# Decoder layer on one core: cross-attention's TensorE work in twelve stretches a unit, and stacks whose rows are interleaved over the partitions

### What is the reference?

```python
x = layernorm(x + self_attention(x))       # 16 heads of 32, q k v o each W plus a LoRA of rank 16, over 256 rows
x = layernorm(x + cross_attention(x, ctx)) # the 256 rows are the channels, the 512 features the positions:
#   q, k, v = Wq x + bq, Wk ctx + bk, Wv ctx + bv     (256 x 512 each)
#   16 heads of 16 channels; scores 512 x 512 a head and batch, times 16 ** -0.5
#   out = Wo softmax(scores) v + bo
x = layernorm(x + ffn(x))                  # fp8-rounded operands, hidden 2048: gelu(x Wg0) * (x Wg1), then Wl
```

### What does the change do?

Cross-attention: both halves of a projection are issued in one slot; the groups of values stand three and five slots apart by turns; both kinds of work meet in places that lie 2, 3 and 3 slots apart, twelve a unit. There are 16 buffers of probabilities in place of 12, the rest of the places in a unit's schedule moves by some slots, and the stacks' copies are spread over six slots for q and six for k. The stacks' rows are ordered head row by head row, three parts of a row together, so that a copy writes every third partition of 48. Self-attention's stacks are interleaved in the same way over 96 partitions, and its copies stay in one slot. At the start, x is loaded in four pieces after the weights of v and q, and the merges of the weights with their LoRA use other banks and another order. Some buffers of the feed-forward phase move, and one of its steps starts two slots later.

```diff
-    STACK_AT = {"q": S, "k": S + 1}
+    STACK_AT = {"q": (S, S, S), "k": (S + 1, S + 1, S + 1)}
...
-            for r, m in enumerate(parts):
-                sp.dma_start(dst[u % 3][r * SDH:(r + 1) * SDH].bitcast(F32),
-                             part[name + m][:, :].bitcast(F32)).then_inc(s_st[u % 3], 16)
+            sp.dma_start(dst[u % 3][r:3 * SDH:3].bitcast(F32),
+                         part[name + parts[r]][:, :].bitcast(F32)).then_inc(s_st[u % 3], 16)
...
         load_w("v")
-        load_xraw(sp, wait, 0)
-        for n in "qko":
-            load_w(n)
+        load_w("q")
+        for c in range(DC):
+            load_xraw(sp, wait, 0, c)
+        load_w("k")
+        load_w("o")
...
-XPROBS = 12
+XPROBS = 12, 16
...
-    MAX_AT, TURN_AT, EXP_AT = S + 8, 2 * S + 10, 2 * S + 18
+    MAX_AT, TURN_AT, EXP_AT = S + 8, 2 * S + 10, 2 * S + 20
     BATCH = 2 * S
-    OUT_AT = EXP_AT + 19
+    GROUP = 4
+    VALUES_AT = (EXP_AT + 9, EXP_AT + 12)
+    OUT_AT = EXP_AT + 22
...
+    LEAVES = {"q": 3, "k": 6, "v": 3, "o": 3}
+    slot_of = {}
     for u in range(U):
-        part_slots["q", u] = [S * u + 2, S * u + 6]
-        part_slots["k", u] = [S * u + 10, S * u + 14]
+        slot_of["q", u] = S * u + 2
+        slot_of["k", u] = S * u + 10
     for b in range(NB):
-        part_slots["v", b, 0] = [BATCH * b + 26, BATCH * b + 30]
-        part_slots["v", b, 1] = [BATCH * b + 50, BATCH * b + 54]
-        part_slots["o", b, 0] = [BATCH * (b + 2) + 58, BATCH * (b + 2) + 62]
-        part_slots["o", b, 1] = [BATCH * (b + 3) + 18, BATCH * (b + 3) + 22]
+        for t in range(CC):
+            slot_of["v", b, t] = BATCH * b + S * t + 26
+            slot_of["o", b, t] = BATCH * (b + 2) + S * t + 50
...
-            for r, m in enumerate(order):
-                for side in range(2):
-                    row = side * 64 + r * XK
-                    sp.dma_start(dst[u % 3][row:row + XK].bitcast(F32),
-                                 part[name][side * 64:side * 64 + 64, m, :].bitcast(F32))\
-                      .then_inc(s_st[u % 3], 16)
+            rows_of = slice(side * 64 + r, side * 64 + XROWS, 3)
+            sp.dma_start(dst[u % 3][rows_of].bitcast(F32),
+                         part[name][side * 64:side * 64 + 64, order[r], :].bitcast(F32)).then_inc(s_st[u % 3], 16)
...
-            if (un := unit(slot, EXP_AT + 34, 1)):
-                values(un[0], 7)
-            if (un := unit(slot, EXP_AT + 6, S - 7)) and un[1] % 4 == 0:
-                values(un[0], un[1] // 4)
+            for odd in range(2):
+                if (un := unit(slot, VALUES_AT[odd])) and un[1] % (2 * GROUP) == 0:
+                    values(un[0], un[1] // GROUP + odd)
...
-            for job, i in parts_in.get(slot, []):
-                project_part(job, i)
+            for job in jobs_in.get(slot, []):
+                for i in range(2):
+                    project_part(job, i)
```

More of the change, by code:

```diff
@@ L154, in self_attention_phase @@
     MERGE = "vqko"
-    merge_bank = {"v": (3, 4, 5, 6), "q": (0, 1, 2, 7), "k": (3, 4, 5, 6), "o": (3, 4, 5, 6)}
+    merge_bank = {"v": (3, 4, 5, 6), "q": (1, 2, 7, 3), "k": (4, 5, 6, 7), "o": (3, 4, 5, 6)}
+    merges = [merge_bank[n][c] for n in MERGE for c in range(DC)]
     pj, mb, eb, od = banks[0:3], banks[3:5], banks[5:7], banks[7]
@@ L195, in self_attention_phase @@
     s_bvh, s_bvl, s_bo, s_bob = s.sem("bvh"), s.sem("bvl"), s.sem("bo"), s.sem("bob")
-    s_xraw, s_xnat = s.sem("xraw"), [s.sem(f"xnat{n}") for n in range(4)]
+    s_xraw, s_xnat = [s.sem(f"xraw{c}") for c in range(DC)], [s.sem(f"xnat{n}") for n in range(4)]
     s_xh, s_xl, s_xl3 = s.sem("xh"), s.sem("xl"), s.sem("xl3")
@@ L258, in two, with load_xraw @@
         return slice(2 * (n % 4), 2 * (n % 4) + 2)
[L260 to L263, removed]
+    def load_xraw(sp, wait, p, c):
+        low_done(wait, p - 1, [c])
+        sp.dma_start(xraw[:, c, :], a["xT"][p].rearrange("(c r) n -> r c n", r=P)[:, c, :])\
+          .then_inc(s_xraw[c], 16)
     def high_x(act, wait, p, c):
-        wait.wait_ge(s_xraw, 16 * (p + 1))
+        wait.wait_ge(s_xraw[c], 16 * (p + 1))
         if c < DC - 1:
@@ L325, in sync @@
             for name in "qk":
-                if (un := unit(slot, STACK_AT[name], 1)):
-                    stack(name, un[0])
+                for r, at_slot in enumerate(STACK_AT[name]):
+                    if (un := unit(slot, at_slot, 1)):
+                        stack(name, un[0], r)
             i = round_tile(slot, 0)
@@ L349, in sync @@
                       .then_inc(s_xnat[n % 4], 16)
-            p, left = divmod(slot - 4, S * SG)
-            if left == 0 and p + 1 < PAIRS:
-                load_xraw(sp, wait, p + 1)
+            p, c = divmod(slot - 4, S * SG)
+            if 0 <= c < DC and p + 1 < PAIRS:
+                load_xraw(sp, wait, p + 1, c)
     def gpsimd(pool):
@@ L435, in scalar @@
             for m in "ba":
-                act.dma_start(lora_raw[m][r * BLOCK:r * BLOCK + RANK], a["lora_" + m]).then_inc(s_lora, 16)
+                act.dma_start(lora_raw[m][r * BLOCK:(r + 1) * BLOCK:2], a["lora_" + m]).then_inc(s_lora, 16)
+        wait.wait_ge(s_lora, 16 * 6)
+        high_lora("v")
+        high_lora("q")
         for c in range(DC):
             high_x(act, wait, 0, c)
-        wait.wait_ge(s_lora, 16 * 6)
-        for n in "vqk":
-            high_lora(n)
+        high_lora("k")
         high_w("v")
@@ L533, in project_chunk @@
                 bank_free(n)
-                if n < 3:
-                    wait.wait_ge(s_wlo, merged("q", n) + 1)
+                if n in merges and n < 3:
+                    wait.wait_ge(s_wlo, merges.index(n) + 1)
             if name == "v":
@@ L575, in add_w @@
             wait.wait_ge(s_w[n], 16)
[L576 to L579, removed]
+            m = merged(n, c)
+            if merges[m] in merges[:m]:
+                wait.wait_ge(s_wlo, max(k for k in range(m) if merges[k] == merges[m]) + 1)
             pe.matmul(banks[merge_bank[n][c]][:, :], ident[:, :], wraw[n][:, c, :], start=True, stop=False)
@@ L600, in bias @@
             last.then_inc(s_bo, 1)
[L602 to L607, removed]
+        for n, c in [*(("v", c) for c in range(DC)), *(("q", c) for c in range(DC - 1))]:
+            add_w(n, c)
+        for n, c in [*(("v", c) for c in range(DC)), *(("q", c) for c in range(DC - 1))]:
+            add_lora(n, c)
+        add_w("q", DC - 1)
+        add_lora("q", DC - 1)
         merge("k")
@@ L660, in low_lora @@
             for m, block, scale in (("b", 1, 1.0), ("a", 2, LORA_SCALE)):
-                rows = slice(block * BLOCK, block * BLOCK + RANK)
+                rows = slice(block * BLOCK, (block + 1) * BLOCK)
                 part = lora[m][rows, names.index(n), :]
@@ L673, in vector @@
         dve.memset(lora_raw["b"][0:3 * BLOCK], 0.0).then_inc(s_zero_rows, 1)
-        for n in "vqk":
-            low_lora(n)
+        low_lora("v")
+        low_lora("q")
         low_w("v")
+        low_lora("k")
+        low_w("q")
         low_lora("o")
-        for n in "qko":
-            low_w(n)
+        low_w("k")
+        low_w("o")
         wait.wait_ge(s_bias, 64)
@@ L827, in cross_attention_phase @@
     oh = r.sb("xa_oh", [P, 2, groups, D], F32R)
-    prob = values.sb("xa_prob", [P, XPROBS, D], F32)
+    prob = [values.sb(f"xa_prob{n}", [P, D], F32) for n in range(XPROBS[0])]
     oc = [rounding.sb(f"xa_oc{n}", [P, D], F32) for n in range(2)]
@@ L831, in cross_attention_phase @@
     of = parts.sb("xa_of", [P, D], F32)
-    ol = mem("output").sb("xa_ol", [P, 2, groups, D], F32R)
+    output = mem("output")
+    ol = output.sb("xa_ol", [P, 2, groups, D], F32R)
+    prob += [output.sb(f"xa_prob{n}", [P, D], F32) for n in range(*XPROBS)]
     r = mem("cross_small")
@@ L849, in cross_attention_phase @@
     STACK_AT = 20
[L850 removed]
+    MAX_AT, TURN_AT, EXP_AT = S + 8, 2 * S + 10, 2 * S + 20
     BATCH = 2 * S
[L852 removed]
+    GROUP = 4
+    VALUES_AT = (EXP_AT + 9, EXP_AT + 12)
+    OUT_AT = EXP_AT + 22
     ONES_AT = 82
     PRELUDE = 5
[L856 removed]
+    LEAVES = {"q": 3, "k": 6, "v": 3, "o": 3}
+    slot_of = {}
     for u in range(U):
[L858 to L859 removed]
+        slot_of["q", u] = S * u + 2
+        slot_of["k", u] = S * u + 10
     for b in range(NB):
[L861 to L864 removed]
+        for t in range(CC):
+            slot_of["v", b, t] = BATCH * b + S * t + 26
+            slot_of["o", b, t] = BATCH * (b + 2) + S * t + 50
     for t in range(CC):
[L866 to L867 removed]
+        slot_of["o", NB - 1, t] = BATCH * (NB + 1) + (58, 62)[t]
     at = {j: n for n, j in enumerate(sorted(slot_of, key=lambda j: slot_of[j]))}
[L869 to L873, removed]
+    jobs_in = {}
+    for job in at:
+        jobs_in.setdefault(slot_of[job], []).append(job)
     m_order = [(S * u + MAX_AT + n, 0, (u, n)) for u in range(U) for n in range(S)]
@@ L878, in cross_attention_phase, with in_turn @@
```

(88 more changed lines are left out.)

10 lines of the change are left out of this document (5 added, 5 removed).

### Where does the old version spend its time?

The page is one execution under the profiler, slowest core; times in us unless marked ns, Lnnn a source line. Parts: engine busy times, 40 slices in busy tenths (PEclk is TensorE's granted clock), DMA queues, the critical chain, the costliest instruction groups (busy, mean ns, idle before and its releaser), DMA issues.

```text
span 2090.7 us, 31790 instructions
## 1 busy us (share of the span) xinstructions
PE 1969.1 (94%) x11460; PEld 1054.3 (50%) x11460; DVE 1506.7 (72%) x2632; ACT 1131.6 (54%) x2117; POOL 979.2 (47%) x968
## 2 busy tenths in 40 slices
PE   7798999999999888999999999999999898999998
PEld 4576776767677643344444434433444333444443
DVE  3455666675656656788878878777888728999997
ACT  3233444444444424687878877777788673333331
POOL 3345555555455422244444434444344226666664
PEclk9899999999999868899999999999999889999999
DMA  5877787878777733465665565655565610111111
GB/s 151 136 140 137 144 154 124 171 126 146 138 132 141 144 56 64 96 105 128 122 124 106 105 112 108 108 100 106 98 113 93 166 40 11 51 41 41 41 61 41
DMA packets 149515, 220.56 MB, mean 105 GB/s; under 512 B 41463, under 2 KB 50167, under 8 KB 148615
## 3 DMA queue, kind: packets, MB, share of 16 engines
q1 hardware_dynamic: 139694, 216.95, 53.2%
q10 hardware_dynamic: 9664, 1.58, 0.6%
HBM read 83.95 MB, written 32.02 MB: 55 GB/s over the span
## 4 chain that ended last, share of the span: by engine, by line
PE 53%; DMA 20%; DVE 11%; POOL 6%; ACT 3%; issue 3%; SPq 3%; ACTq 0%; POOLq 0%; DVEq 0%
PE bank L1302 8%; PE bank L1596 8%; PE bank L1267 7%; PE bank L85 6%; DMA xa_sums<-xa_oc 5%; DMA sa_kst<-sa_part_kl 5%; PE bank L1572 4%; PE bank L86 4%; PE bank L87 4%; DMA inv<-xa_sums 4%; PE bank L1310 4%; PE bank L567 3%; DMA xa_den<-inv 3%; PE bank L622 2%; DVE xa_mneg L1345 2%
## 5 line engine op out<-in xcount | busy, mean ns | idle before, releaser
L1345 DVE TENSOR_REDUCE xa_mneg<-bank 128x1 f32<-128x512 f32 x1024 | 657.9, 681 | 200.8 <-PE bank L1310 197.4
L1167 ACT ACTIVATE xa_prob<-bank 128x512 f32<-128x512 f32 x1024 | 568.8, 600 | 211.7 <-PE bank L1302 202.5
L1310 PE MATMUL bank<-xa_kst,xa_qst 48*128 48x512 f32 x1024 | 414.6, 477 | 19.1 <-DVE xa_mneg L1345 14.5
L1302 PE MATMUL bank<-xa_qst,xa_kst 49*128 49x512 f32 x1024 | 400.9, 463 | 16.1 <-ACT xa_prob L1167 15.9
L458 ACT ACTIVATE sa_prob<-bank 128x512 f32<-128x512 f32 x256 | 152.4, 598 | 370.7 <-PE bank L622 370.1
L1302 PEld LDWEIGHTS bank<-xa_qst,xa_kst 49*128 49x128 f32 x1024 | 162.8, 190 | 333.1 <-ACT xa_prob L1167 259.0
L1267 PE MATMUL bank<-xa_prob,xa_v 128*32 128x512 f32 x2048 | 285.5, 631 | 0.0
L1504 POOL TENSOR_TENSOR ff_total<-ff_prod,ff_mag 128x512 f32<-128x512 bf16 x128 | 194.5, 1520 | 108.9 <-DVE ff_mag L1620 108.9
L692 DVE TENSOR_REDUCE sa_mneg<-bank 128x2 f32<-128x512 f32 x256 | 164.2, 682 | 51.6 <-PE bank L635 51.3
L1310 PEld LDWEIGHTS bank<-xa_kst,xa_qst 48*128 48x128 f32 x1024 | 165.1, 191 | 55.1 <-DVE xa_mneg L1345 39.0
L1548 ACT ACTIVATE ff_gelu<-bank 128x512 bf16<-128x512 f32 x128 | 75.5, 592 | 161.2 <-PE bank L1596 161.1
(11 more groups left out here) (191 smaller groups left out, 3729.9 us busy)
## 6 DMA issues: line engine op xcount, KB each, us to landing
xa_qst<-xa_part_q SPq DMA_DIRECT2D x192, 128.0 KB, 5.3
xa_kst<-xa_part_k SPq DMA_DIRECT2D x192, 128.0 KB, 6.4
sa_qst<-sa_part_qh SPq DMA_DIRECT2D x64, 256.0 KB, 6.3
sa_kst<-sa_part_kh SPq DMA_DIRECT2D x64, 256.0 KB, 8.8
xa_den<-inv SPq DMA_DIRECT2D x64, 256.0 KB
sa_xraw<-xT SPq DMA_DIRECT2D x8, 1024.0 KB, 8.2
sa_qst<-sa_part_ql SPq DMA_DIRECT2D x32, 256.0 KB, 6.0
sa_kst<-sa_part_kl SPq DMA_DIRECT2D x32, 256.0 KB, 10.2
```

The costliest lines, as they stand in the source:

```text
L1167: act.activation(prob[:, e % XPROBS, :], banks[eb[e]][:, :], ACT.Exp, scale=X_SCALE)\
L1302: pe.matmul(banks[eb[e]][:, :], kst[u % 3][rows_of, head // 2, t * P:(t + 1) * P], qst[u % 3][rows_of, head // 2, :], start=True, stop=Tru ...
L1310: pe.matmul(banks[mb[m]][:, :], qst[u % 3][rows_of, n // 8, t * P:(t + 1) * P], kst[u % 3][rows_of, n // 8, :], start=True, stop=True).the ...
L1345: dve.tensor_reduce(mneg[:, u % 2, column:column + 1], banks[mb[m]][:, :], AX.X, ALU.max, negate=True).then_inc(s_mfree, 1)
```

### How long did it take before?

| what | before |
|---|---|
| time, median of 3 (lowest to highest) | 2103.29 us (2097.13 to 2109.44) |
| profiled execution, its span | 2092.57 us, 2090.7 us |
| mean granted TensorE clock | 0.953 |
| busy TensorE matmul, VectorE, ScalarE, GpSimd | 1969.1, 1506.7, 1131.6, 979.2 us |
| ScalarE exponentials of cross-attention, L1167 | x1024, 568.8 us, mean 600 ns |
| TensorE waits, 0 to 60 us, for the DMA of weights (L580) | 6.6 and 6.6 us |
| TensorE waits, 60 to 600 us, for the row of maxima (L622) | 12.7 us in 5 |

### What was predicted before the run?

The prediction took TensorE as the bound in the middle of cross-attention. From 2103 us it took 46 for joints, added 8 for new waits, and took 5 for the start and 4 for stacks: 2056 us, range 2020 to 2090.

### What happened to the run time?

Change in run time: -2.4%.

The kernel after takes 2053.09 us (2047.7 to 2054.9, 4 runs) against 2103.51 us of before (4 runs). The ratio is 0.9757, with a 95% interval of 0.9722 to 0.9791: faster by 50 us, 3 us beside the forecast. Ratios and intervals are of fast runs alone, while a median is of all runs (three of before's thirteen beside the first group of experiments were slow), so where the two differ a gain in us is worked out from the ratio.

A forecast was written before the change was run, and what follows sets the result against it.

The forecast's parts named there:

- Stacks that land sooner lie mostly off the path: 4 us.: Stack copies spread over more partitions land sooner, but mostly off the path, so they save only 4 us.
- Four joints of each kind save 1.44 us a unit, 46 us in all.: Cross-attention: joining projection parts saves 0.17 us each, score stretches 0.19 us; four of each a unit, 46 us over 32 units.
- what shortens TensorE's sequence shortens the kernel: Middle of cross-attention: TensorE is busy 197.36 of 200 us, so shortening its sequence shortens the kernel if other engines keep up.
- 8 us off for new waits: Cross-attention: denser TensorE work runs closer to VectorE, three banks just buffer three maxima; new waits there cost 8 us.
- The rival that the forecast named: Cross-attention: longer stretches overrun VectorE's and ScalarE's banks, costing 150 us against 46 saved; ends near 2130 us; slower, chance 0.08.
- The feed-forward part is as before.: Feed-forward phase: its time was claimed to stay as before, with no term in the sum.
- The finer start takes about 5 us off.: Start of the kernel: finer loads take about 5 us from TensorE's first wait for weights.

### Why the time was as forecast and the reasons were not

**The main cause of the gain is the row order of the stacks, not the joined stretches.** With nothing but the rows of both phases' stacks interleaved the kernel took 2016.8 us against 2098.8 us beside it, at a ratio of 0.965 (0.9578 to 0.9722): 73 us by the ratio. Self-attention's stacks alone gave 32 of them (2059.0 us, 0.9845). Against that the kernel after, which has the new places of cross-attention on top, is 22 to 36 us slower (ratio 0.9757 against 0.965, or 2053 against 2017 us). The new places in the kernel before, with contiguous stacks, took 2217.8 us (ratio 1.0611): TensorE waited 44.5 us there for copies of k's stack. The new start alone gives nothing that can be measured (ratio 1.0005).

**"Stacks that land sooner lie mostly off the path: 4 us."** This step failed, by a factor of eighteen: the stacks gave 73 us. It left out three things. In self-attention TensorE waited 18.1 us for copies and for the row of maxima, which moves by DMA too (12.7 us of that stand in the table of before), and only 3.9 us once the rows were interleaved there. With the waits the granted clock changed: in self-attention it rose from 0.96 to 1.00. And small transfers were slow while the DMA engines were full: in cross-attention 8 KB of sums took 7.79 us, against under 1.9 us when the engines were all but idle. VectorE was idle for 1.55 us until they came, and the clock was then 0.50 to 0.54 for 10 us. VectorE waited for these sums 10.7 us in 13 waits from 800 to 1560 us, and not once when the stacks were interleaved.

**Why the interleaved copies are faster.** A copy writes the same bytes into as many partitions, 16 in cross-attention and 32 in self-attention; but these are every third of 48 (of 96) and no longer consecutive. Landing fell from 5.3 and 6.4 us to 3.5 and 3.3 us when the rows alone were changed, and the queue's share of DMA time from 53.2% to 38.5%. The Trainium skill, "SBUF — State Buffer", section "Door 1: The DMA port swizzle", says that DMA bandwidth depends on how many of the 16 SBUF ports the partitions of a transfer reach; by its table 16 consecutive partitions reach 4 ports, every third of 48 reaches 8, 32 consecutive ones 8, and every third of 96 all 16. The measured landings agree in direction. No other stride was run, so that the ports are the cause is not shown here.

**"Four joints of each kind save 1.44 us a unit, 46 us in all."** The forecast was that joining four pairs of projection halves and four pairs of score stretches saves the extra time at the borders between kinds of matmul. TensorE's sequence did get shorter, and by about that size: with half of the columns of maxima and exponentials left out, an undisturbed unit takes 24.3 us in the new places and 25.9 us in the old with the same stacks. The Trainium skill, "TensorEngine Tiling (Array Packing)", section Key Properties, says that a change of tiling mode drains TensorE; the traces agree in direction, with 0.32 to 0.34 us at a border against 0.23 to 0.24 us inside a stretch. What failed is the step from there to the sum. The forecast said that what shortens TensorE's sequence shortens the kernel, with 8 us off for new waits. At full load an undisturbed unit fell only from 26.6 to 26.1 us, the unit beside it rose from 27.1 to 27.6 us or more, and over 26 units the new places took 716.0 us against 697.3 us, a loss of 18.7 us. From 800 to 1560 us TensorE waited 37 us for banks that ScalarE and VectorE had still to free, against 3 us in the old places. With the lighter consumers the same 26 units gained 11.9 us (661.0 against 672.9 us), so the load of the two engines makes 30.6 us of difference between the places. The rival that the forecast named, stretches that overrun the banks, is the direction in which it went, at about half of the 150 us that it was given (the 46 us eaten up and 22 to 36 us more).

**"The feed-forward part is as before."** It is not. From the last row of maxima to the end, after takes 427.4 us and the old places with the same stacks 410.2 us. A wait of 9.7 us stands ahead of that, for a stack copy that was issued behind 4 MB of feed-forward weights and landed 12.57 us later. In the stretch itself there are 30 us in which the granted clock is 0.60 and 0.50; 0.50 is the lower level, 1.2 GHz. The old places had 0.96 and 0.81 at that point. Only part of the 17 us is firm: kernels that differ from after by one placement on ScalarE or by when k's copies are issued took 414.9 to 424.1 us for the same stretch, each in one execution. Kernel after, then both stacks interleaved in the old places:

```profile
1640.00:1655.00 15.00, 14.05 (x48) 4.46 (x45) 0.25 (x1) 10.17 (x21) 2.89 (x3) 0.60 0.11 36
1655.00:1670.00 15.00, 14.74 (x47) 5.24 (x45) 0.25 (x1) 8.80 (x17) 1.27 (x1) 0.50 0.06 20
```

```profile
1617.00:1632.00 15.00, 14.37 (x74) 5.26 (x72) 1.88 (x4) 12.67 (x25) 3.71 (x6) 0.96 0.11 36
1632.00:1647.00 15.00, 14.04 (x58) 5.45 (x57) 4.96 (x11) 6.94 (x12) 3.58 (x3) 0.81 0.07 20
```

**"The finer start takes about 5 us off."** Alone it brought the first row of maxima 3 us forward, and at the end no difference clear of an interval of some 10 us to either side.

So the forecast of 2056 us was met by two large errors that nearly cancelled: 46 us expected from the joints, whose places cost 22 to 36 us instead, and 4 us expected from the stacks, which gave 73. That the sum came out within 3 us is luck.

**What stays open.** Which of the consumers' limits holds the longer stretches back at full load: computing the normalised x of cross-attention four slots later took 40.5 us of idle time away from ScalarE and left the 26 units at 715.8 us, which speaks for the three banks, but another number of banks was not tried. The rounding of the output still made ScalarE wait. The new places came with 16 buffers of probabilities, moved buffers of the feed-forward phase and stack copies over six slots; only k's copies were put back into one slot (710.1 us against 716.0 us for the 26 units, one execution each). What lowers the clock at the end of cross-attention was not isolated either: with the six copies of k's stack issued in one slot the long wait only moved by a unit (9.29 us, for an exponential).

### What carries over to other kernels?

When many small copies gather rows, look at which partitions each one writes: the same bytes into as many partitions, but every third of a wider range in place of consecutive ones, took a third to a half less time, and that cleared waits for other transfers, in which these copies are never named. A share of DMA time above 1 in a few windows is a warning even if the average is 0.5: the chain of waits through a single slow 8 KB transfer shows what it costs. A shorter sequence on the busiest engine is worth its full size only if the next engines have slack in bursts too; measure that slack with lighter consumers before counting the saving, and try both halves of a change apart, since here one half alone was faster than the whole, and the other alone slower than the kernel before.

### What did the runs show of the hardware?

- 8 KB took 7.79 us to land at a DMA share of 1.11, behind six stack copies into 16 consecutive partitions each, and under 1.9 us at a share of 0.02.
- The same stack copies landed in 5.3 to 6.4 us into 16 consecutive partitions and in 3.3 to 3.5 us into every third of 48, with nothing else changed.
- Maxima that came about 1.5 us late, with TensorE listed as busy nearly all the time, were followed by 10 us at a granted clock of 0.50 to 0.54: a unit that costs 27 us then took 32.6 us. A busy share close to 1 does not show such a loss; the number of matmuls in a window does (19 against 30 in 5 us).
- With halved work on ScalarE and VectorE and only 3 us of listed waits for them before, two units of the old places still fell from 53.7 to 51.8 us. That short waits hide in the times of matmuls that overlap in the two halves of the array is a guess; no run tested it.
